# Field-attention tower: scores in batches of four quads, five relu buffers, and the softmax square in a finished tile's buffer

**Profile.** One profiled execution on the slowest core, in us unless ns is written; L12 is line 12 of the kernel. 1 busy time (PEld: TensorE's weight loads), 2 busy tenths in 40 slices (PEclk: granted clock), 3 DMA queues, 4 the chain that ended last, 5 costly groups with the idle time before them and its releaser, 6 DMA issues.

```text
span 621.2 us, 12414 instructions
## 1 busy us (share of the span) xinstructions
PE 600.6 (97%) x4995; PEld 443.3 (71%) x4995; DVE 567.9 (91%) x361; ACT 520.3 (84%) x646; POOL 226.6 (36%) x143
## 2 busy tenths in 40 slices
PE   3789999999999999999999999999999999999998
PEld 2679888877776777777766777777766777765765
DVE  3599999999999999999999999999999999999943
ACT  2879999999998898888898889978898878788641
POOL 6784788847888478888000000000000000000000
PEclk9899999999999999999999999999999999999999
DMA  2113111130114423121302000010002511002200
GB/s 64 43 40 153 33 33 34 35 153 23 32 34 111 161 60 73 33 67 31 141 0 79 22 22 23 22 44 1 2 1 70 165 43 43 22 1 87 64 36 14
DMA packets 44237, 32.86 MB, mean 53 GB/s; under 512 B 22867, under 2 KB 40534, under 8 KB 43670
## 3 DMA queue, kind: packets, MB, share of 16 engines
q1 hardware_dynamic: 39382, 15.03, 9.5%
q0 software_dynamic: 4800, 17.05, 8.6%
HBM read 20.98 MB, written 11.08 MB: 52 GB/s over the span
## 4 chain that ended last, share of the span: by engine, by line
PE 70%; DVE 14%; issue 12%; ACT 2%; POOL 1%; DMA 1%; DVEq 0%; ACTq 0%
PE pp L849 30%; PE pp L834 16%; PE pp L882 14%; DVE low L476 8%; DVE prod L433 4%; PE pp L892 4%; PE pp L800 2%; PE pp L925 1%; POOL rows L382 1%; PE pp L941 1%; DVE zT L502 1%; ACT fm L697 1%; PE pp L808 1%; DVE neg_max L516 0%; ACT high L689 0%
## 5 line engine op out<-in xcount | busy, mean ns | idle before, releaser
L697 ACT ACTIVATE fm<-pp,attn_b_sb 128x512 f32<-128x512 f32 (+9 forms) x396 | 313.8, 835 | 69.5 <-PE pp L849 45.9
L433 DVE TENSOR_TENSOR prod<-emb 128x2112 f32<-128x2112 f32 (+5 forms) x140 | 302.8, 2168 | 23.0 <-ACT emb L629 9.4
L476 DVE TENSOR_TENSOR low<-prod,high 128x1536 fp32r<-128x1536 f32 (+3 forms) x132 | 220.8, 1673 | 8.7 <-ACT high L689 7.9
L398 POOL DMA_INDIRECT rows<-in_tbl_dram,ids_sb x99 | 180.8, 1826 | 51.2 <-issue 29.3
L689 ACT ACTIVATE high<-prod 128x1536 fp32r<-128x1536 f32 (+3 forms) x132 | 189.2, 1433 | 2.5 <-DVE prod L433 2.4
L849 PE MATMUL pp<-high,w_hi 128*128 128x512 f32 (+3 forms) x396 | 172.5, 436 | 0.6 <-ACT fm L697 0.6
L834 PE MATMUL pp<-prod,wT 128*128 128x288 f32 (+5 forms) x528 | 160.8, 427 | 5.8 <-DVE prod L433 4.8
L849 PE MATMUL pp<-low,w_hi 128*128 128x512 f32 (+3 forms) x396 | 151.5, 383 | 0.3 <-DVE low L476 0.3
L849 PE MATMUL pp<-high,w_lo 128*128 128x512 f32 (+3 forms) x396 | 150.8, 381 | 0.0
L882 PE MATMUL pp<-fm,diag 128*32 128x264 f32 (+4 forms) x2816 | 129.5, 329 | 1.4 <-issue 1.3
L834 PEld LDWEIGHTS pp<-prod,wT 128*128 128x128 f32 x528 | 94.0, 190 | 51.5 <-issue 25.4
(11 more groups left out here) (74 smaller groups left out, 150.6 us busy)
## 6 DMA issues: line engine op xcount, KB each, us to landing
rows_scratch<-rows POOLq DMA_DIRECT2D x4, 2048.0 KB, 7.3
yrows<-rows_scratch SPq DMA_DIRECT2D x29, 256.0 KB
rows<-in_tbl_dram,ids_sb POOLq DMA_INDIRECT x132, 3.3
square_scratch<-square SPq DMA_DIRECT2D x4, 528.0 KB, 2.7
ymat<-square_scratch SPq DMA_DIRECT2D x116, 16.0 KB
rows<-in_W_top_dram SPq DMA_DIRECT2D x1, 768.0 KB, 5.3
emb<-rows_scratch SPq DMA_DIRECT2D x1, 768.0 KB, 8.5
square_scratch<-ytmp SPq DMA_DIRECT2D x1, 512.0 KB, 3.9
```

What stands on the lines that cost most here:

```text
L398: pool.indirect_dma_start(out=rows[:, f, :], out_offset=None, in_=tables[f], in_offset=bass.IndirectOffsetOnAxis(ap=ids_sb[:, t, f:f + 1], ...
L433: return nc.vector.tensor_tensor(o, a, b, ALU.mult)
L476: nc.vector.tensor_tensor(low[:, s, 0:YBANKS * sh.ycols].rearrange("p (c g i) -> p c g i", c=YBANKS, g=sh.rows), split_pairs(n), high[:, s ...
L697: return nc.scalar.activation(dst, src, ACT.Relu, bias=attn_b_sb[:, 0:1])
```

**Timings so far.**

- time, median of 3: 623.09 us
- the profiled execution: 623.02 us, span 621.2 us, granted clock 0.997
- TensorE busy: 600.6 us (97%), 4995 instructions
- VectorE busy: 567.9 us (91%)
- ScalarE busy: 520.3 us (84%)
- GpSimd busy: 226.6 us (36%)
- score matmuls (L882): 2816 instructions, 129.5 us busy, 14% of the chain that ended last
- split products (L849): 30% of that chain
- direct products (L834): 16% of that chain

**Computes.**

```python
row, col = np.triu_indices(33, k=1)                 # 528 pairs of 33 fields
inner = x[:, row] * x[:, col]                       # x: gathered embeddings, 512 x 33 x 128
fm = relu(einsum('bpd,ad->bpa', inner, attn_W) + attn_b)
scores = einsum('ba,bpa->bp', gnn_feature, fm)
attn = softmax(scores, axis=1)
attn_output = einsum('bp,bpd->bd', attn, inner) * 100.0
z = concatenate([gnn_feature, attn_output], axis=1)
h = concatenate([z, gnn_feature], axis=1)
h = maximum(h @ W_top1 + b_top1, 0.0)               # 512
h = maximum(h @ W_top2 + b_top2, 0.0)               # 256
y = h @ W_top3                                      # 512 x 1, all float32
```

**Patch.** From the second tile on scores run four quads at a time, behind the split product of the next quad; the first tile keeps batches of two. The relus have five buffers, and where the next slot's relu needs a buffer of the batch now being scored, ScalarE makes it after this slot's remaining relus. `s_scores` counts quads instead of batches. `square` lies in the columns from 1536 on of a finished tile's `emb` buffer, cleared by GpSimd, and the gnn features and attention weights are loaded into `emb[1]`. One clearing of VectorE at the start is gone.

```diff
+SCORED = 4
+HELD = 5
+SQUARE_AT = (TILE - CUT * QUAD) // STACK * DIM
-        fm = sb("fm", [128, 4, SLOT_COLS])
-        gnn_sb = sb("gnn_sb", [128, TILES, DIM])
+        fm = sb("fm", [128, HELD, SLOT_COLS])
-        wn = sb("wn", [128, DIM])
-        square = sb("square", [128, WIDE * FIELDS])
+        gnn_sb = emb[1][:, 0:TILES * DIM].rearrange("p (t a) -> p t a", a=DIM)
+        wn = emb[1][:, TILES * DIM:(TILES + 1) * DIM]
+        def square_of(u):
+            return emb[(u + 2) % 3 if u < TILES - 1 else 1][:, SQUARE_AT:SQUARE_AT + WIDE * FIELDS]
+        def score_batches():
+            ends = (SLOTS0,) + tuple(begin(t) for t in range(2, TILES)) + (begin(TILES - 1) + CUT, ALL)
+            first, out = 0, []
+            for end in ends:
+                n = 2 if end == SLOTS0 else SCORED
+                out += [(f, min(f + n, end)) for f in range(first, end, n)]
+                first = end
+            return out
+        batches = score_batches()
+        batch_behind = {end: (first, end) for first, end in batches}
+        def held(n):
+            return max(n - HELD + 1, 0)
+        def scored_behind(n):
+            return next(end for first, end in batches if n < end)
...
# gpsimd, at the end
+            for u in range(1, TILES - 1):
+                pool.wait_ge(s_z, YEVENTS * u)
+                pool.memset(square_of(u), 0.0).then_inc(s_clear, 1)
...
# vector
-            nc.vector.memset(square[:, :], 0.0).then_inc(s_zero, 1)
...
                     dve.wait_ge(s_square_out, 16 * u)
+                    dve.wait_ge(s_clear, min(u, TILES - 2))
...
# scalar
             def relu_x(n):
                 act.wait_ge(s_xmm, n + 1)
-                wait(act, s_scores, batches_done(n - 4))
+                wait(act, s_scores, held(n))
...
+                late = n + 1 >= HELD and n + 1 < ALL and scored_behind(n + 1 - HELD) == n
                 if n + 1 < ALL:
                     high_part(n + 1)
-                    relu_x(n + 1)
+                    if not late:
+                        relu_x(n + 1)
...
                     if j == 0:
                         wait(act, s_z, YEVENTS * (t - 1))
+                        if t > 1:
+                            act.wait_ge(s_square_out, 16 * t)
...
                 relu_y(n)
+                if late:
+                    relu_x(n + 1)
# tensor
-            def score(m):
-                for n in (2 * m, 2 * m + 1):
+            def score(quads):
+                for n in quads:
...
-                last.then_inc(s_scores, 1)
+                    last.then_inc(s_scores, 1)
...
                 split(n)
-                if n % 2 == 0 and n > 0:
-                    score(n // 2 - 1)
-            score(ALL // 2 - 1)
+                if n in batch_behind:
+                    score(range(*batch_behind[n]))
+            score(range(*batch_behind[ALL]))
```

More of the change, by code:

```diff
@@ L197, in field_attention_tower @@
         s_inv = sem("s_inv")
+        s_clear = sem("s_clear")
         s_band = sem("s_band")
@@ L289, in split_pairs @@
                       ap=[[AHEAD * SLOT_COLS, 128], [sh.yb, YBANKS], [sh.pairs, sh.rows], [1, sh.yb]])
-        def batches_done(n):
-            return n // 2 + 1 if n >= 0 else 0
         block = ctx.enter_context(nc.Block())
@@ L299, in _ @@
             sp.dma_start(ids_sb[:, :, :], ids.rearrange("(t p) f -> p t f", p=128)).then_inc(s_ids, 16)
-            sp.dma_start(wn[:, :], attn_w).then_inc(s_wload, 16)
-            sp.dma_start(gnn_sb[:, :, :], gnn.rearrange("(t p) a -> p t a", p=128)).then_inc(s_wload, 16)
+            sp.dma_start(wn, attn_w).then_inc(s_wload, 16)
+            sp.dma_start(gnn_sb, gnn.rearrange("(t p) a -> p t a", p=128)).then_inc(s_wload, 16)
             sp.dma_start(attn_b_sb[:, :], attn_b.rearrange("(a o) -> a o", o=1)).then_inc(s_wload, 16)
@@ L312, in store_square @@
                 sp.wait_ge(s_square, u + 1)
-                sp.dma_start(dst, square0 if u == 0 else square[:, FIELDS:SQUARE]).then_inc(s_square_out, 16)
+                sp.dma_start(dst, square0 if u == 0 else square_of(u)[:, FIELDS:SQUARE]).then_inc(s_square_out, 16)
                 sp.wait_ge(s_square_out, 16 * (u + 1))
@@ L339, in _ @@
                 sp.wait_ge(s_rows_out, 16 * (t + 1))
-                sp.wait_ge(s_zero, 5)
+                sp.wait_ge(s_zero, 4)
                 y_loads(t, 0)
@@ L419, in _ @@
             nc.vector.tensor_tensor(w_lo[:, :], wT[:, :], w_hi[:, :], ALU.subtract).then_inc(s_split_w, 1)
-            dve.wait_ge(s_zero, 5)
+            dve.wait_ge(s_zero, 4)
             def pairs(n, first, ring, e, w, at_a, at_b, outer, inner):
@@ L506, in _ @@
             half = FIELDS - SHIFTS
-            wrapped = AP(tensor=square, offset=half * FIELDS,
-                         ap=[[WIDE * FIELDS, 128], [FIELDS, SHIFTS], [1, SHIFTS]])
+            wrapped = [[TILE * WIDE, 128], [FIELDS, SHIFTS], [1, SHIFTS]]
             ring_end = AP(tensor=soft, offset=(SHIFTS - 1) * FIELDS + half,
                           ap=[[2 * PAIRS, 128], [1 - FIELDS, SHIFTS], [FIELDS, SHIFTS]])
-            band = AP(tensor=square, offset=FIELDS, ap=[[WIDE * FIELDS, 128], [FIELDS, SHIFTS], [FIELDS + 1, FIELDS]])
+            band = [[TILE * WIDE, 128], [FIELDS, SHIFTS], [FIELDS + 1, FIELDS]]
             def softmax_max(u):
@@ L518, in softmax_max @@
                 else:
-                    dve.wait_ge(s_scores, ALL // 2)
+                    dve.wait_ge(s_scores, ALL)
                     nc.vector.tensor_reduce(neg_max[:, :], pp[:, SCX:SCX + 2, 0:PAIRS // 2], axis=mybir.AxisListType.XY,
@@ L534, in softmax_scale @@
                     dve.wait_ge(s_square_out, 16 * u)
-                    scaled(wrapped, ring_end).then_inc(s_band, 1)
+                    dve.wait_ge(s_clear, min(u, TILES - 2))
+                    e = emb[(u + 2) % 3 if u < TILES - 1 else 1]
+                    scaled(AP(tensor=e, offset=SQUARE_AT + half * FIELDS, ap=wrapped), ring_end).then_inc(s_band, 1)
                     dve.wait_ge(s_band, u)
-                    scaled(band, expd[:, :].rearrange("p (s i) -> p s i", i=FIELDS)).then_inc(s_square, 1)
+                    scaled(AP(tensor=e, offset=SQUARE_AT + FIELDS, ap=band), expd[:, :].rearrange("p (s i) -> p s i", i=FIELDS)).then_inc(s_square, 1)
                     return
@@ L664, in make_diag @@
                 if q >= 2:
-                    act.wait_ge(s_scores, strip_end(q - 2))
+                    act.wait_ge(s_scores, strip_slots(q - 2)[1])
                 dst = AP(tensor=diag[q % 2], offset=32, ap=[[STRIP_COLS, 128], [32, STRIP]])
@@ L673, in _ @@
             nc.scalar.activation(w_hi[:, :], wT[:, :], ACT.Copy).then_inc(s_split_w, 1)
-            act.wait_ge(s_zero, 5)
+            act.wait_ge(s_zero, 4)
             act.wait_ge(s_copied, 1)
@@ L693, in relu @@
                 sh = shape(n)
-                dst = AP(tensor=fm, offset=n % 4 * SLOT_COLS + first,
-                         ap=[[4 * SLOT_COLS, 128], [width, banks], [sh.pairs, sh.rows], [1, width]])
+                dst = AP(tensor=fm, offset=n % HELD * SLOT_COLS + first,
+                         ap=[[HELD * SLOT_COLS, 128], [width, banks], [sh.pairs, sh.rows], [1, width]])
                 src = pp[:, bank:bank + banks, 0:sh.rows * width].rearrange("p c (g i) -> p c g i", g=sh.rows)
@@ L712, in scores_out @@
             def scores_out(u):
-                act.wait_ge(s_scores, (begin(u + 1) if u < TILES - 1 else begin(u) + CUT) // 2)
+                act.wait_ge(s_scores, begin(u + 1) if u < TILES - 1 else begin(u) + CUT)
                 wait(act, s_square, u)
@@ L748, in _ @@
                 for q in range(2, STRIPS):
-                    if n == 2 * strip_begin(q) + (q <= TILE // STRIP):
+                    if n == strip_slots(q)[0] // 2 * 2 + (q <= TILE // STRIP):
                         make_diag(q)
@@ L853, in split @@
                 last.then_inc(s_ymm, 1)
-            def score(m):
[L857 to L861, removed]
-                for n in (2 * m, 2 * m + 1):
+            def score(quads):
+                for n in quads:
+                    t, k = place(n)
+                    if t > 0 and k == 0:
+                        pe.wait_ge(s_sc_out, t)
+                    if t == TILES - 1 and k == CUT:
+                        pe.wait_ge(s_sc_out, TILES)
                     pe.wait_ge(s_diag, strip_of(n) + 1)
@@ L878, in score @@
                             for g in range(QUAD):
-                                row, at = row_of(n) + r + g, n % 4 * SLOT_COLS + (r + g) * sh.pairs + c * width
-                                rhs = AP(tensor=fm, offset=at, ap=[[4 * SLOT_COLS, 128], [1, width]])
+                                row, at = row_of(n) + r + g, n % HELD * SLOT_COLS + (r + g) * sh.pairs + c * width
+                                rhs = AP(tensor=fm, offset=at, ap=[[HELD * SLOT_COLS, 128], [1, width]])
                                 window = 32 + 32 * (row % STRIP) - row // QUAD
```

**Outcome.** The kernel now needs 1.8% more time.

The changed kernel takes 633.97 us (median of 6 runs, 633.38 to 634.94) against 622.58 us (6 runs, 621.78 to 623.37) for the kernel before: the ratio is 1.0184, interval 1.0171 to 1.0197. It is 11.4 us slower. The forecast was 618.8 us, with a range of 614.5 to 623.0.

The account below looks back on a forecast made before the run. TensorE was taken as nearly the bound (139.63 of 140.00 us busy), VectorE close behind (135.75). From 623.1 us, 4 surviving of the 7.4 freed and 0.3 at the last quad were subtracted: 618.8 us, range 614.5 to 623.0.

Parts of the forecast that it names:

- Each score block costs TensorE a fixed 0.31 us, so 24 fewer free it of 7.4: Score batches from the second tile on: 0.21 us fixed plus entry 0.10 each; 24 batches instead of 48 free 7.4 us.
- the last quad alone, 1.06 us: Final one-quad batch, 598.13 to 599.19 us; set against two quads' 1.91, it gave 0.85 per added quad and 0.21 fixed.
- About 4 of the 7.4 us survive: End time: of TensorE's 7.4 us freed about 4 remain, as TensorE will sometimes wait for a product or low part.
- VectorE's 9.9 us of idle time: VectorE's idle time over three stretches, 9.9 us together, taken to limit the gain; part of it unusable gaps between instructions.
- The way to a slower kernel that was named: Held-back relu delays ScalarE's next high part about 0.7 us in 24 batches; half of 17 us reaches TensorE: about 625; slower 0.11.
- The square, its clearing and the waits cost nothing: The square's clearing on GpSimd and its store, both off the chain, were forecast to cost nothing.
- The last quad no longer waits for its relu: Kernel's end: last quad's scores start 0.33 us late waiting for its relu; that wait disappears, counted as 0.3 us.

**Why the prediction was wrong.**

**The main cause.** Scoring four quads at a time lets TensorE outrun the two engines that feed it. The change makes TensorE alternate between a 3.70 us score block, in which it finishes no product that the other engines could read and frees none of the two-deep product, high and low buffers, and a run of four quads. Without transposes such a quad takes TensorE about 3.15 us, while its product and low part take VectorE 2.36 + 1.75 = 4.1 us and its high part and relus ScalarE 1.49 + 0.74 + 1.70 = 3.9 us. The average over both phases is nearly balanced (before, VectorE was busy 135.75 us of 140.00 and TensorE 139.63), so what either engine fails to do because of the block can't be made up. Behind every such block ScalarE stands idle for 1.3 to 1.8 us until TensorE delivers again. With the high and low parts formed for only a third of their columns and all else of the change kept, the time fell from 633.97 to 611.15 us, and batches of four were 8.0 us faster than batches of two (611.15 against 619.15) where they had been 11.3 us slower (633.97 against 622.68). The batches are thus worth 8.0 us to TensorE, and the two engines that are outrun take 11.4 + 8.0 = 19.4 us.

- **Each score block costs TensorE a fixed 0.31 us, so 24 fewer free it of 7.4: right in size, partly by luck.** With both engines' work cut the saving is 8.0 us over 24 blocks, 0.33 us each, and a whole cycle with batches of two takes 18.18 us against 17.85 with four. But it is made up otherwise than forecast, and two misses cancel. Within the blocks it is 0.12 us (3.82 against 3.70), not 0.21: the last quad alone, 1.06 us, was a poor measure, as each further quad in a block takes 0.89. At the entry it is 0.10, as forecast. The forecast left out about 0.1 at the direct product behind a block, from whose start to the next stage it takes 1.07 us instead of 0.97. The Trainium skill's "TensorEngine Tiling (Array Packing)", Key Properties, says that changing the tiling mode drains TensorE; the score matmuls use 32 columns of the array and the rest 128, and the traces are in line with it: the step at the entry is 0.32 instead of 0.23 us and at the exit 0.42 us pass without a weight load, while a direct product right behind a split product starts after 0.23 us.
- **About 4 of the 7.4 us survive: wrong, and the step that failed.** The forecast took VectorE's 9.9 us of idle time as slack that bounds the gain, and thought of TensorE's run of four quads as something that uses up part of it. Idle time over a stretch bounds a gain only if the engine can work ahead into it. Behind a block a finished product waited 4.9 us for its high part, 3.9 of them until the split product that read its buffer had ended (3.1 us in all before). A longer block turned the idle time into more idle time (VectorE 132.18 us busy of 140 after, 135.75 before), and the loss isn't bounded by the gain. The sum had no term for it; it let 3.4 us of the gain be lost, and 19.4 were.
- **ScalarE left out of the bound.** To bound the gain the forecast weighed only VectorE. ScalarE was busy just 84% of the span, yet it's the engine that feeds VectorE the high parts and TensorE the free relu banks, in order. With only VectorE's low part cut the kernel still took 625.48 us, and its chain held 15% ScalarE; with the high part cut as well it took 611.15. Of the chain that ended last ScalarE went from 2% to 13%.
- **The way to a slower kernel that was named: not the mechanism, as far as it was tested.** The forecast said that the relu held back until a batch has begun could delay the next high part by 0.7 us, that VectorE's low part would wait for it in each of 24 batches, and gave this about 625 us. With batches of three, which need no held-back relu, the kernel already loses the 5.0 us that 15 fewer batches should be worth (an estimate, at 0.33 each) and 1.8 more (624.46 against 622.68 with two). Holding the relu back there anyway adds 0.2 us, within the noise. With batches of four VectorE doesn't wait at that low part behind any block; its waits stand one low part later, 9.4 to 10.4 us after a block's start, and ScalarE idles 1.3 to 1.8 us for TensorE in between. The range ended at 623.0 although this way alone stood at 625.
- **The square, its clearing and the waits cost nothing: right.** With batches of two and all of these in place the kernel took 622.68 us, a ratio of 1.0000 to the kernel before.
- **The last quad no longer waits for its relu: right.** The last block has no gap. In the changed kernel the 0.3 us don't show in the time: VectorE's longest wait for a high part, 3.4 us, stands 5.3 us before that block. Where both engines' work was cut they are a part of the 8.0 us, as with batches of two the last block held TensorE 2.23 us instead of 1.92.

**What stays open.** That the engines are outrun is shown by cutting their work; that it is the depth of two of the buffers which keeps them from working ahead is read from the trace and not tested, as no run varied it. The loss to waits grows faster than the block: 6.8 us (5.0 + 1.8) with three quads, 19.4 with four. Why isn't known. Batches of four without the held-back relu weren't tried, as they need a sixth relu buffer (the fifth took the place that `square`, the gnn features and the attention weights had); in the trace no other engine waits for what it delays, but its effect on the time at four quads wasn't measured. How the 22.8 us that the cuts bring to batches of four divide between the engines isn't unique either: VectorE's cut alone gives 8.5, and ScalarE's was only measured on top of it.

**What to carry to other kernels.**

Before batching one stage of a pipelined loop, compare the pace of the burst between batches, not the average, with the pace of every engine that feeds it, and ask how many slots ahead those may work. Here two-deep buffers bore a block of two quads at no cost in most cycles, and one of four cost 19.4 us. An engine that is 84% busy and works in order can be the one that is outrun. Whether a switch between stages is worth removing can be settled by making the other engines' work artificially small: here that showed 8.0 us behind a change that lost 11.4.

**What the hardware showed that was not expected.**

Merging two score blocks (matmuls into 32 columns of the array between matmuls into 128) is worth 0.33 us to TensorE: 0.12 inside the block (3.70 against 3.82), 0.10 on the way in (0.32 against 0.23 us between starts, once instead of twice) and about 0.1 at the first matmuls after it (1.07 against 0.97 us). The same cycle of four quads takes 18.18 us with two blocks of two and 17.85 with one of four, where TensorE waits for no other engine.
